# Group 0's queries projected in one piece, and small work moved between GpSimd, ScalarE and SyncE, in an attention and mixture-of-experts kernel

## The chip, the cores and the metric

One Trainium2 chip, eight NeuronCores in two dies of four. Each core runs the same program on one sequence of the batch; the cores exchange nothing. The time is device microseconds of the slowest core, so one late core sets it.

## What is computed

A decoder layer in float32 on a batch of eight sequences of 256 tokens with 128 channels: cross-attention with 16 heads of 8 channels, then four dense experts whose outputs are mixed with softmax shares of the two best.

```python
xn = layernorm(x)
q, k, v = xn @ wq.T + bq, ctx @ wk.T + bk, ctx @ wv.T + bv     # 16 heads of 8
p = softmax(where(mask == 0, -inf, q @ k.T / sqrt(8)))
x = x + (p @ v) @ wo.T + bo
x = x + sum_e share_e(layernorm(x)) * ((silu(xn2 @ gate_e + gb_e) * (xn2 @ up_e + ub_e)) @ down_e + db_e)
```

## The kernel before

Each engine has its own program, written out by hand in order; semaphores join them. An instruction that waits holds up everything behind it on its engine.

**Start.** SyncE (SP) issues nearly all transfers on one queue (lines 208 to 224): `x`, the query and key weights, the context, the constants `cst`, the mask of query tile 0, the value weights, the mask of tile 1, `bv`, `bo`, then the experts' weights. `cst` holds the identity matrix (128 columns) and 54 columns of small constants. GpSimd sets a few buffers (lines 244 to 250) and makes the reciprocal deviations of the layer norm with `pow` (line 254). VectorE makes the normalised `xn` in two tiles of 128 tokens (line 459). TensorE runs 20 matmuls on a constant to keep itself busy (line 733), then transposes each `xn` tile against the identity (line 728); VectorE copies each result to `xnT` (line 482).

**Projections.** The 16 heads lie in four groups. For `n` = 1 (keys, from the context) and `n` = 0 (queries, from `xnT`) and each group `g`, ScalarE has copied the weights four times side by side into `wqk` (line 318, one 512-column copy per `n`); TensorE projects (line 723) in the order `PROJ`; ScalarE makes the low rows `qkhi` (line 327) from the result; VectorE subtracts and packs (`pack`, line 469). Query group 0 is cut: its first 128 tokens are projected third, the other 128 later (line 759, "late", with its own low rows at line 334 and packing at line 476). From packed queries `by_head` makes one masked copy per head: VectorE for group 0 of tile 0 (line 201, called at line 511), GpSimd for all others (lines 270 to 277).

**Units.** Eight units, unit `u` being query tile `u // 4` and group `u % 4`, run as a pipeline. `score(u, half)` (line 769) gives TensorE's scores of two heads; VectorE's `tops` (line 524) adds the mask and takes each row's maximum; ScalarE takes the exponentials (line 347); TensorE transposes the probabilities (line 787), VectorE and ScalarE copy them (lines 535, 354, 359), TensorE weighs the values (line 803). Between units 0 and 2 VectorE also packs the remaining groups and adds `bv` to the values in PSUM (`make_values`, line 488), and TensorE waits for that add before the second half of unit 1, whose scores go into the bank that held the values (line 772). A one-column memset of `turn` stands ahead of each unit's tops (line 519). `EARLY_WARM` constant matmuls follow the scores of units 0 and 1 (line 863).

**After the units** come the output projection, the second layer norm and the experts (lines 906 to 938): 44 steps in which TensorE is busy without a gap, and which the change does not touch.

Of the kernel before, what the change touches and what calls it, by code (L numbers as in the profile page):

```python
# [18 lines left out]
G = 4  # L19
# [35 lines left out]
def program(nc, x, ctxT, mask, wts, wo_heads, bv, bo, consts, wpair, wlast, biases, dbT, router, shares, out):  # L55
    ctx = ExitStack()
    with ctx:
# [8 lines left out]
        ident = cst[:, C_ID:C_ID + P]  # L66
# [20 lines left out]
        vaug = sb("vaug", [P, QT, HEADS, VW])  # L87
        probsum, rsum = sb("probsum", [P, DIRECT, HG]), sb("rsum", [P, DIRECT, HG])
        turn = sb("turn", [P, UNITS])
# [37 lines left out]
        xnT_bank, v_bank, warm_bank, idle_bank = bank[4], bank[3], bank[4], bank[1]  # L127
        late_bank = bank[6][:, S:S + P]
# [25 lines left out]
        s_proj, s_v, s_vaug = sem("qk_projected"), sem("v_projected"), sem("values_made")  # L154
        s_qkhi, s_pack = sem("qk_low_rows_rounded"), sem("qk_packed")
        s_late, s_late_lo, s_late_pack = sem("late_projected"), sem("late_low_rows_rounded"), sem("late_packed")
        s_warm = sem("warm_set")
# [36 lines left out]
        def width(n, g):  # L194

            return P if (n, g) == (0, 0) else S

# [9 lines left out]
        def _(sp):  # L207
# [35 lines left out]
        def _(pool):  # L243
# [21 lines left out]

            key_bias(0)
# [45 lines left out]
        def _(act):  # L312
            act.wait_ge(s_pset, 2)
            act.activation(preload[:, 0:1], one[:, :], ACT.Exp)

            act.wait_ge(s_wqkv, 16)
            for n in (1, 0):
                act.activation(wqk[:, n, :, :, :], w4[:, n, :].rearrange("p (g c) -> p g c", g=G).unsqueeze(2)
                               .to_broadcast([P, G, 4, 32]), ACT.Copy).then_inc(s_wqk, 1)
            act.wait_ge(s_cst, 16)  # L320

            def low_rows(n, g):
# [3 lines left out]
                w = width(n, g)  # L326
                act.activation(qkhi[:, g, n, 0:w], proj_bank[n, g][:, 0:w], ACT.Identity, bias=bqk_sb[:, 1, n, g:g + 1],
                               scale=cst[:, C_LO + n:C_LO + n + 1]).then_inc(s_qkhi, 1)

            def low_rows_late():  # L330

                act.wait_ge(s_late, 1)
                act.wait_ge(s_pack, packed(1, 2))
                act.activation(qkhi[:, 0, 0, P:S], late_bank, ACT.Identity, bias=bqk_sb[:, 1, 0, 0:1],
                               scale=cst[:, C_LO:C_LO + 1]).then_inc(s_late_lo, 1)

            for n, g in PROJ[0:6]:
                low_rows(n, g)
# [36 lines left out]
            for u in range(UNITS):  # L375
                exponentials(u)
                if u == 0:
                    for n, g in PROJ[6:8]:
                        low_rows(n, g)
                    low_rows_late()  # L380
# [64 lines left out]
        def _(dve):  # L445
# [19 lines left out]
            def pack(n, g):  # L465

                dve.wait_ge(s_qkhi, packed(n, g) if g < G - 1 else len(PROJ))
                w = width(n, g)
                dve.scalar_tensor_tensor(out=qkpack[:, g, n, 0:w], in0=proj_bank[n, g][:, 0:w],  # L469
                                         scalar=bqk_sb[:, 0, n, g:g + 1], in1=qkhi[:, g, n, 0:w].bitcast(F32),  # L470
                                         op0=ALU.add, op1=ALU.subtract).then_inc(s_pack, 1)

            def pack_late():

                dve.wait_ge(s_late_lo, 1)
                dve.scalar_tensor_tensor(out=qkpack[:, 0, 0, P:S], in0=late_bank, scalar=bqk_sb[:, 0, 0, 0:1],
                                         in1=qkhi[:, 0, 0, P:S].bitcast(F32),
                                         op0=ALU.add, op1=ALU.subtract).then_inc(s_late_pack, 1)

            def copy_xnT(t):  # L480
                dve.wait_ge(s_tx, t + 1)
                dve.tensor_copy(xnT[:, t * P:(t + 1) * P], xnT_bank[:, t * P:(t + 1) * P]).then_inc(s_xnT, 1)

            def make_values():
                dve.wait_ge(s_v, 1)
                dve.wait_ge(s_bv, 16)
                dve.wait_ge(s_pset, 4)
                dve.tensor_tensor(vaug[:, :, :, 0:DK], v_bank[:, 0:S].rearrange("p (t h d) -> p t h d", t=QT, d=DK),  # L488
                                  bv_sb[:, :].rearrange("p (h d) -> p h d", d=DK).unsqueeze(1)
                                  .to_broadcast([P, QT, HEADS, DK]), ALU.add).then_inc(s_vaug, 1)  # L490
# [21 lines left out]
            pack(*PROJ[3])  # L512

            def tops(u):
# [4 lines left out]
                dve.memset(turn[:, u:u + 1], 0.0)  # L519
# [50 lines left out]
            for u in range(UNITS):  # L570
                tops(u)
                if u == 0:
                    make_values()
# [3 lines left out]
                if u == 1:  # L577
# [475 lines left out]
```

## Time and profile before

| | us |
|---|---|
| median of three runs | 135.76 (135.47 to 136.21) |
| the profiled execution | 136.31 |
| its longest span, core 2 | 134.5 |
| spans of the eight cores | 132.5 to 134.5 |
| TensorE busy on core 2 | 126.8 (94%) |
| ScalarE, VectorE, GpSimd busy on core 2 | 115.5, 100.7, 99.6 |

A span runs from the first to the last instruction of one core. A timeline row gives its start and its length in microseconds from the span's start, the engine (PE is TensorE, PEld its weight loads, DVE VectorE, ACT ScalarE, POOL GpSimd, SPq SyncE's queue), the line, the operation, what is written from what is read, and in brackets the idle time before it with what ended that time. "xN" merges N instructions of one kind; the length is then from the first start to the last end, and overlapping ones show as less than N times one length.

### The profile page before, as it was taken

The numbers are of one execution on the slowest core, as the hardware profiler recorded it, in microseconds if no ns is written. First come the engines' busy times: TensorE is split into PE (matmuls) and PEld (weight loads), VectorE is DVE, ScalarE is ACT, GpSimd is POOL, SyncE is SP. The second block draws the span as 40 slices with busy tenths as digits, with TensorE's granted clock in tenths as the row PEclk, the third lists the DMA queues.
The fourth block names the chain that finished last, engine by engine and source line by source line (L and its number), as shares of the span: only waits on it lengthen the run. The fifth ranks groups of instructions, "written<-read, shape, count | busy, mean of one in ns | idle before, by whom it ended". The sixth has DMA issues, their size and how long they took to land.

```text
span 134.5 us, 3227 instructions; the slowest of 8 cores (132.5 to 134.5 us)
## 1 busy us (share of the span) xinstructions
PE 126.8 (94%) x1103; PEld 119.0 (89%) x1103; DVE 100.7 (75%) x286; ACT 115.5 (86%) x250; POOL 99.6 (74%) x74
## 2 busy tenths in 40 slices
PE   7995699999889999999999999999999999999990
PEld 5683588877679999999999999999999999999990
DVE  0696989996536898886867689779686876967682
ACT  4569689995559999999999999999999999999750
POOL 3444699993307999998998888999887899898200
PEclk9999779999999999999999999999999999999999
DMA  2618971344000777777459998666777666200001
GB/s 92 149 20 262 259 254 41 92 121 136 9 0 5 189 158 217 182 195 220 116 150 177 288 277 267 175 215 143 205 197 174 212 149 214 91 0 0 5 0 39
DMA packets 8800, 19.14 MB, mean 142 GB/s; under 512 B 1224, under 2 KB 3024, under 8 KB 8784
## 3 DMA queue, kind: packets, MB, share of 16 engines
q1 hardware_dynamic: 8784, 18.94, 51.1%
q8 instruction: 9, 0.15, 0.6%
q14 instruction: 7, 0.06, 0.2%
HBM read 18.80 MB, written 0.14 MB: 141 GB/s over the span
## 4 chain that ended last, share of the span: by engine, by line
PE 84%; DVE 5%; DMA 4%; SPq 2%; issue 2%; POOL 1%; ACT 0%
PE bank L906 15%; PE bank L909 15%; PE bank L907 15%; PE bank L933 8%; PE bank L926 7%; PE bank L927 7%; PE bank L787 5%; DMA bv_sb<-in_bv 4%; PE bank L803 3%; PE bank L775 3%; DVE bank L524 1%; DVE qkpack L469 1%; POOL qhead L201 1%; PE bank L937 0%; PE bank L842 0%
## 5 line engine op out<-in xcount | busy, mean ns | idle before, releaser
L289 POOL TENSOR_TENSOR wlo<-wraw,whi 128x768 fp32r<-128x768 f32 (+1 forms) x44 | 80.9, 1841 | 12.8 <-ACT whi L424 11.8
L673 DVE SCALAR_TENSOR_TENSOR bank<-bank,wbias,gact 128x256 f32<-128x256 f32 x84 | 37.3, 488 | 20.9 <-ACT gact L402 20.9
L906 PE MATMUL bank<-xhi,whi 128*128 128x256 f32 x172 | 48.7, 283 | 0.4 <-ACT xhi L367 0.4
L909 PE MATMUL bank<-xlo,whi 128*128 128x256 f32 x172 | 48.3, 281 | 0.0
L907 PE MATMUL bank<-xhi,wlo 128*128 128x256 f32 x172 | 48.2, 281 | 0.0
L402 ACT ACTIVATE gact<-bank,wbias 128x256 f32<-128x256 f32 x88 | 37.4, 483 | 3.8 <-PE bank L909 2.2
L424 ACT ACTIVATE whi<-wraw 128x768 fp32r<-128x768 f32 (+1 forms) x41 | 35.2, 858 | 0.1
L906 PEld LDWEIGHTS bank<-xhi,whi 128*128 128x128 f32 x172 | 32.3, 188 | 0.6 <-ACT xhi L367 0.6
L909 PEld LDWEIGHTS bank<-xlo,whi 128*128 128x128 f32 x172 | 32.6, 189 | 0.0
L907 PEld LDWEIGHTS bank<-xhi,wlo 128*128 128x128 f32 x172 | 32.3, 188 | 0.0
L690 DVE TENSOR_TENSOR hlo<-bank,hhi 128x512 fp32r<-128x512 f32 x40 | 27.3, 683 | 0.2
L418 ACT ACTIVATE hhi<-bank 128x512 fp32r<-128x512 f32 x40 | 24.5, 612 | 0.0
L926 PE MATMUL bank<-hhi,whi 128*128 128x256 f32 x84 | 22.0, 284 | 0.0
L927 PE MATMUL bank<-hhi,wlo 128*128 128x256 f32 x84 | 22.0, 282 | 0.0
L933 PE MATMUL bank<-hlo,whi 128*128 128x256 f32 x84 | 17.3, 283 | 0.0
L927 PEld LDWEIGHTS bank<-hhi,wlo 128*128 128x128 f32 x84 | 16.0, 190 | 0.0
L926 PEld LDWEIGHTS bank<-hhi,whi 128*128 128x128 f32 x84 | 15.8, 188 | 0.0
L347 ACT ACTIVATE prob<-bank,negtop 128x256 f32<-128x256 f32 x32 | 13.2, 481 | 0.7 <-DVE negtop L524 0.7
L524 DVE CUSTOM_DVE_ANT_0 bank<-bank,maskb 128x256 f32<-128x256 f32 x32 | 12.8, 449 | 0.6 <-PE bank L775 0.6
L933 PEld LDWEIGHTS bank<-hlo,whi 128*128 128x128 f32 x84 | 13.1, 189 | 0.0
L775 PE MATMUL bank<-qkpack,qhead 128*128 128x256 f32 x32 | 8.5, 355 | 2.6 <-DVE vaug L488 1.4
L201 POOL TENSOR_TENSOR qhead<-qkpack,cst 128x512 fp32r<-128x512 f32 x7 | 7.1, 1044 | 4.7 <-DVE qkpack L469 4.7
(123 smaller groups left out, 138.6 us busy)
## 6 DMA issues: line engine op xcount, KB each, us to landing
wraw<-in_wpair SPq DMA_DIRECT2D x40, 384.0 KB, 3.8
wraw<-in_wlast SPq DMA_DIRECT2D x4, 320.0 KB, 3.1
mixb<-shares SPq DMA_DIRECT2D x1, 512.0 KB, 7.2
mask_sb<-in_mask SPq DMA_DIRECT2D x2, 128.0 KB, 3.6
x<-in_x SPq DMA_DIRECT2D x1, 128.0 KB, 2.4
w<-in_wts SPq DMA_DIRECT2D x1, 128.0 KB, 2.3
ctx_sb<-in_ctxT SPq DMA_DIRECT2D x1, 128.0 KB, 3.2
w<-in_wts SPq DMA_DIRECT2D x2, 64.0 KB, 6.1
```

What stands on the lines that cost most here:

```text
L289: pool.tensor_tensor(lo[:, 0:w], raw[:, 0:w], hi[:, 0:w].bitcast(F32), ALU.subtract).then_inc(s_w, 1)
L402: ins = act.activation(gact[m % 2][0:rows, c * S:(c + 1) * S], gate_bank[m % 2][0:rows, c * S:(c + 1) * S], ACT.Silu, bias=wbias[0:rows, e ...
L418: act.activation(hhi[m % HID_RING][:, :], up_bank[m % UP_RING][:, :], ACT.Copy).then_inc(s_hhi, 1)
L424: act.activation(whi[m % SPLIT_RING][:, 0:w], wraw[m % RAW_RING][:, 0:w], ACT.Copy).then_inc(s_wha, 1)
L673: ins = dve.scalar_tensor_tensor(out=dst, in0=src, scalar=bias, in1=gate, op0=ALU.add, op1=ALU.mult)
L690: dve.tensor_tensor(hlo[m % HID_RING][:, :], up_bank[m % UP_RING][:, :], hhi[m % HID_RING][:, :].bitcast(F32), ALU.subtract).then_inc(s_hl ...
L906: pe.matmul(dst, hi, xhi[:, :], start=True, stop=False)
L907: pe.matmul(dst, lo, xhi[:, :], start=False, stop=False)
L909: return pe.matmul(dst, hi, xlo[:, :], start=False, stop=True)
L926: pe.matmul(dst, hi[:, at[c]], high[c], start=(pair, c) == (0, 0), stop=False)
L927: pe.matmul(dst, lo[:, at[c]], high[c], start=False, stop=False)
L933: ins = pe.matmul(dst, hi[:, at[c]], low[c], start=False, stop=False)
```

## The change

The identity gets a buffer of its own, made by GpSimd. The other 54 columns of constants are loaded by a transfer that ScalarE issues. `bv` moves one transfer forward on SyncE's queue, which no longer carries the constants. The weight copies of ScalarE are split: group 0 of keys, group 0 of queries, the other keys, and, behind the low rows of the first two projections, the other queries. Queries of group 0 are projected in one piece, second in the order; the late projection, its low rows and its packing go. The two transpositions of `xn` write two PSUM banks, the first ahead of the first projection. ScalarE copies the raw values out of PSUM, and GpSimd adds `bv` to that copy; TensorE's second half of unit 1 waits for the copy. GpSimd's mask of tile 1 moves behind the heads of group 3. The `turn` memsets go. One warm matmul fewer at the front, ten in place of two after unit 1's scores.

```diff
-PROJ = [(1, 0), (1, 1), (0, 0), (0, 1), (1, 2), (0, 2), (1, 3), (0, 3)]
+PROJ = [(1, 0), (0, 0), (1, 1), (0, 1), (1, 2), (0, 2), (1, 3), (0, 3)]
 DIRECT = 2
-FRONT_WARM, GAP_WARM, EARLY_WARM, TAIL_WARM = 20, 1, 2, 8
+FRONT_WARM, GAP_WARM, EARLY_WARM, TAIL_WARM = 19, 1, (2, 10), 8
...
-        ident = cst[:, C_ID:C_ID + P]
+        ident_sb = sb("ident_sb", [P, P])
+        ident = ident_sb[:, :]
...
-        xnT_bank, v_bank, warm_bank, idle_bank = bank[4], bank[3], bank[4], bank[1]
-        late_bank = bank[6][:, S:S + P]
+        xnT_bank, v_bank, warm_bank, idle_bank = [bank[4], bank[5]], bank[3], bank[4], bank[1]
...
             sp.dma_start(x0[:, :, :], x.rearrange("(t p) c -> p t c", p=P)).then_inc(s_x, 16)
             sp.dma_start(w4[:, 0:2, :], wts[:, 0:2, :]).then_inc(s_wqkv, 16)
             sp.dma_start(ctx_sb[:, :], ctxT).then_inc(s_ctx, 16)
-            sp.dma_start(cst[:, :], consts).then_inc(s_cst, 16)
             by_tile = mask.rearrange("(t p) k -> p t k", p=P)
             sp.dma_start(mask_sb[:, 0, :], by_tile[:, 0, :]).then_inc(s_mask, 16)
             sp.dma_start(w4[:, 2:3, :], wts[:, 2:3, :]).then_inc(s_wv, 16)
+            sp.dma_start(bv_sb[:, :], bv.partition_broadcast(P)).then_inc(s_bv, 16)
             sp.dma_start(mask_sb[:, 1, :], by_tile[:, 1, :]).then_inc(s_mask1, 16)
-            sp.dma_start(bv_sb[:, :], bv.partition_broadcast(P)).then_inc(s_bv, 16)
             sp.dma_start(bo_sb[:, :], bo.partition_broadcast(P)).then_inc(s_bo, 16)
...
+            pool.affine_select(ident, one[:, :].to_broadcast([P, P]), pattern=[[-1, P]], compare_op=ALU.is_equal, fill=0.0, base=0,
+                               channel_multiplier=1).then_inc(s_ident, 1)
...
+            def make_values():
+
+                pool.wait_ge(s_vcopy, 1)
+                pool.wait_ge(s_bv, 16)
+                pool.wait_ge(s_pset, 4)
+                pool.tensor_tensor(vaug[:, :, :, 0:DK], values[:, :].rearrange("p (t h d) -> p t h d", t=QT, d=DK),
+                                   bv_sb[:, :].rearrange("p (h d) -> p h d", d=DK).unsqueeze(1)
+                                   .to_broadcast([P, QT, HEADS, DK]), ALU.add).then_inc(s_vaug, 1)
 
             key_bias(0)
             for r in range(2):
@@ -271,8 +276,8 @@
                 pool.wait_ge(s_pack, packed(0, g))
                 by_head(pool, g, 0, HG, 0).then_inc(s_qhp, 1)
                 if g == 1:
-                    key_bias(1)
-            pool.wait_ge(s_late_pack, 1)
+                    make_values()
+            key_bias(1)
             for g in range(G):
                 by_head(pool, g, 0, HG, 1).then_inc(s_qhp, 1)
...
             act.activation(preload[:, 0:1], one[:, :], ACT.Exp)
+            act.dma_start(cst[:, C_LO:C_ALL], consts[:, C_LO:C_ALL]).then_inc(s_cst, 16)
+
+            def copy_weights(n, g0, g1):
+
+                act.activation(wqk[:, n, g0:g1, :, :], w4[:, n, 32 * g0:32 * g1].rearrange("p (g c) -> p g c", c=32).unsqueeze(2)
+                               .to_broadcast([P, g1 - g0, 4, 32]), ACT.Copy).then_inc(s_wqk, 1)
 
             act.wait_ge(s_wqkv, 16)
-            for n in (1, 0):
-                act.activation(wqk[:, n, :, :, :], w4[:, n, :].rearrange("p (g c) -> p g c", g=G).unsqueeze(2)
-                               .to_broadcast([P, G, 4, 32]), ACT.Copy).then_inc(s_wqk, 1)
+            copy_weights(1, 0, 1)
+            copy_weights(0, 0, 1)
+            copy_weights(1, 1, G)
             act.wait_ge(s_cst, 16)
...
-            def low_rows_late():
...
-            for n, g in PROJ[0:6]:
+            low_rows(*PROJ[0])
+            low_rows(*PROJ[1])
+            copy_weights(0, 1, G)
+            for n, g in PROJ[2:4]:
+                low_rows(n, g)
+            act.wait_ge(s_v, 1)
+            act.activation(values[:, :], v_bank[:, 0:S], ACT.Copy).then_inc(s_vcopy, 1)
+            for n, g in PROJ[4:6]:
                 low_rows(n, g)
...
-            def pack_late():
...
-                dve.tensor_copy(xnT[:, t * P:(t + 1) * P], xnT_bank[:, t * P:(t + 1) * P]).then_inc(s_xnT, 1)
...
-            def make_values():
...
+                dve.tensor_copy(xnT[:, t * P:(t + 1) * P], xnT_bank[t][:, 0:P]).then_inc(s_xnT, 1)
...
+            for t in range(QT):
+                copy_xnT(t)
             dve.wait_ge(s_cst, 16)
-            copy_xnT(0)
             pack(*PROJ[0])
-            copy_xnT(1)
-            for n, g in PROJ[1:3]:
-                pack(n, g)
+            pack(*PROJ[1])
 
             dve.wait_ge(s_pack, packed(0, 0))
             for j in range(0, HG, 2):
                 by_head(dve, 0, j, j + 2, 0).then_inc(s_qhd, 1)
+            pack(*PROJ[2])
             pack(*PROJ[3])
 
...
-                dve.memset(turn[:, u:u + 1], 0.0)
...
                 tops(u)
-                if u == 0:
-                    make_values()
                 if u < 2:
                     for n, g in PROJ[4 + 2 * u:6 + 2 * u]:
                         pack(n, g)
-                if u == 1:
-                    pack_late()
...
-                pe.transpose(xnT_bank[:, t * P:(t + 1) * P], xn[:, t, :], ident).then_inc(s_tx, 1)
+                pe.transpose(xnT_bank[t][:, 0:P], xn[:, t, :], ident).then_inc(s_tx, 1)
...
             pe.wait_ge(s_warm, 1)
             keep_warm(FRONT_WARM, warm_bank)
+            pe.wait_ge(s_ident, 1)
+            transpose_xn(0)
             pe.wait_ge(s_wqk, 1)
             pe.wait_ge(s_ctx, 16)
             project(*PROJ[0])
-            pe.wait_ge(s_cst, 16)
-            transpose_xn(0)
+            transpose_xn(1)
+            keep_warm(GAP_WARM, idle_bank)
+            pe.wait_ge(s_wqk, 2)
+            pe.wait_ge(s_xnT, 2)
             project(*PROJ[1])
-            keep_warm(GAP_WARM, idle_bank)
-            pe.wait_ge(s_xnT, 1)
-            transpose_xn(1)
-            pe.wait_ge(s_wqk, 2)
+            pe.wait_ge(s_wqk, 3)
             project(*PROJ[2])
+            pe.wait_ge(s_wqk, 4)
+            project(*PROJ[3])
             pe.wait_ge(s_wv, 16)
             for kt in range(QT):
                 ins = pe.matmul(v_bank[:, kt * P:(kt + 1) * P], ctx_sb[:, kt * P:(kt + 1) * P], w4[:, 2, :],
                                 start=True, stop=True)
             ins.then_inc(s_v, 1)
-            keep_warm(GAP_WARM, idle_bank)
-            pe.wait_ge(s_xnT, 2)
-            project(*PROJ[3])
-
             pe.wait_ge(s_pack, packed(1, 0))
-            pe.matmul(late_bank, wqk[:, 0, 0, :, :].rearrange("p q c -> p (q c)"), xnT[:, P:S],
-                      start=True, stop=True).then_inc(s_late, 1)
             project(*PROJ[4])
...
                 if (u, half) == (1, 1):
-                    pe.wait_ge(s_vaug, 1)
+                    pe.wait_ge(s_vcopy, 1)
...
                 if u < 2:
-                    keep_warm(EARLY_WARM, warm_bank)
+                    keep_warm(EARLY_WARM[u], warm_bank)
```

Not shown: the half width of query group 0's buffers (`width`) and the semaphores of the late projection go, and the functions whose first line alone stands here as removed (`low_rows_late`, `pack_late`, VectorE's `make_values`) go whole.

## Rows read from the trace of the kernel before

**Rows 1.** Cores view: spans and granted clocks of cores 0, 2 and 3.

```profile
core 0: 132.5 us, clock 1.000
...
core 2: 134.5 us, clock 0.987
...
core 3: 132.7 us, clock 1.000
```

**Rows 2.** Core 2, DMA issues: KB each, us from issue to landing.

```profile
bv_sb<-in_bv SPq DMA_DIRECT2D x1, 64.0 KB, 7.9
```

**Rows 3.** Core 2, timeline: start us, us, engine, line, operation, [idle before <-releaser].

```profile
12.02 0.42 DVE L488 TENSOR_TENSOR vaug<-bank,bv_sb 128x256 f32<-128x256 f32 x1 [1.08 <-issue]
...
16.69 0.80 PE L775 MATMUL bank<-qkpack,qhead 128*128 128x256 f32 x2
```

**Rows 4.** Core 2, one stretch: busy us per engine, then PEclk, DMA share, GB/s.

```profile
16.00:18.00 2.00, 1.89 (x10) 1.49 (x8) 1.81 (x12) 1.53 (x5) 2.00 (x3) 0.50 0.90 290
```

**Rows 5.** Core 2, timeline of the start and the projections.

```profile
3.93 1.07 POOL L254 TENSOR_TENSOR rstd<-mv,expo 128x1 f32<-128x1 f32 x2 [2.15 <-DVE mv L455]
...
5.09 0.67 PE L723 MATMUL bank<-ctx_sb,wqk 128*128 128x256 f32 x2
...
6.45 0.33 PE L728 MATMUL bank<-cst,xn 128*128 128x128 f32 x1
...
6.86 0.28 DVE L482 COPY xnT<-bank 128x128 f32<-128x128 f32 x1
...
9.23 0.59 PE L723 MATMUL bank<-xnT,wqk 128*128 128x256 f32 x2
...
9.66 0.59 PE L723 MATMUL bank<-ctx_sb,wqk 128*128 128x256 f32 x2
...
12.85 0.39 PE L733 MATMUL bank<-warm 128*128 128x256 bf16 x2
```

**Rows 6.** Core 3, timeline of the start.

```profile
4.85 1.15 ACT L318 ACTIVATE wqk<-w 128x512 f32<-128x512 f32 x2 [2.63 <-DMA w<-in_wts]
...
5.52 0.34 DVE L459 TENSOR_SCALAR xn<-x,mv,rstd 128x128 f32<-128x128 f32 x1 [0.31 <-POOL rstd L254]
...
5.53 0.70 PE L723 MATMUL bank<-ctx_sb,wqk 128*128 128x256 f32 x2 [0.43 <-ACT wqk L318]
...
6.33 0.57 ACT L327 ACTIVATE qkhi<-bank,cst 128x256 fp32r<-128x256 f32 x1 [0.34 <-PE bank L723]
```

**Rows 7.** Core 4, timeline of the start.

```profile
5.82 0.80 PE L723 MATMUL bank<-ctx_sb,wqk 128*128 128x256 f32 x2 [0.50 <-DMA ctx_sb<-in_ctxT]
...
6.46 0.27 PE L728 MATMUL bank<-cst,xn 128*128 128x128 f32 x1
```

**Rows 8.** Core 0, timeline from the first unit's tops to unit 3.

```profile
9.44 0.43 DVE L524 CUSTOM_DVE_ANT_0 bank<-bank,maskb 128x256 f32<-128x256 f32 x1
...
10.11 0.56 ACT L327 ACTIVATE qkhi<-bank,cst 128x256 fp32r<-128x256 f32 x1 [0.45 <-PE bank L723]
...
10.57 1.56 ACT L347 ACTIVATE prob<-bank,negtop 128x256 f32<-128x256 f32 x4
...
10.93 0.42 DVE L488 TENSOR_TENSOR vaug<-bank,bv_sb 128x256 f32<-128x256 f32 x1
...
11.27 0.87 DVE L469 SCALAR_TENSOR_TENSOR qkpack<-bank,cst,qkhi 128x256 fp32r<-128x256 f32 x2
...
13.32 0.51 PE L775 MATMUL bank<-qkpack,qhead 128*128 128x256 f32 x2 [1.17 <-POOL qhead L201]
...
15.60 0.51 PE L775 MATMUL bank<-qkpack,qhead 128*128 128x256 f32 x2 [0.67 <-POOL qhead L201]
...
16.15 0.43 DVE L524 CUSTOM_DVE_ANT_0 bank<-bank,maskb 128x256 f32<-128x256 f32 x1
```

**Rows 9.** Core 2, groups by line and form to 38 us: xcount | busy us, mean ns.

```profile
L387 ACT ACTIVATE inverse<-bank 128x256 f32<-128x256 f32 x1 | 0.4, 384 | 0.7 <-PE bank L812 0.7
...
L282 POOL TENSOR_TENSOR xb<-x,bo_sb 128x256 f32<-128x256 f32 x1 | 0.7, 737 | 0.0
```

More of the change, by code:

```diff
@@ L86, in program @@
         qhead = sb("qhead", [P, G, HG, S], F32R)
-        vaug = sb("vaug", [P, QT, HEADS, VW])
+        values, vaug = sb("values", [P, S]), sb("vaug", [P, QT, HEADS, VW])
         probsum, rsum = sb("probsum", [P, DIRECT, HG]), sb("rsum", [P, DIRECT, HG])
-        turn = sb("turn", [P, UNITS])
         negtop = [sb(f"negtop{r}", [P, HG]) for r in range(4)]
@@ L153, in program @@
         s_wqk, s_tx, s_xnT = sem("wqk_copied"), sem("xn_transposed"), sem("xnT_copied")
-        s_proj, s_v, s_vaug = sem("qk_projected"), sem("v_projected"), sem("values_made")
+        s_proj, s_v, s_vcopy, s_vaug = sem("qk_projected"), sem("v_projected"), sem("values_copied"), sem("values_made")
         s_qkhi, s_pack = sem("qk_low_rows_rounded"), sem("qk_packed")
-        s_late, s_late_lo, s_late_pack = sem("late_projected"), sem("late_low_rows_rounded"), sem("late_packed")
-        s_warm = sem("warm_set")
+        s_warm, s_ident = sem("warm_set"), sem("identity_made")
         s_qhd, s_qhp = sem("qhead_made_vector"), sem("qhead_made_pool")
@@ L325, in low_rows @@
                 act.wait_ge(s_proj, packed(n, g) if g < G - 1 else len(PROJ))
-                w = width(n, g)
-                act.activation(qkhi[:, g, n, 0:w], proj_bank[n, g][:, 0:w], ACT.Identity, bias=bqk_sb[:, 1, n, g:g + 1],
+                act.activation(qkhi[:, g, n, :], proj_bank[n, g], ACT.Identity, bias=bqk_sb[:, 1, n, g:g + 1],
                                scale=cst[:, C_LO + n:C_LO + n + 1]).then_inc(s_qkhi, 1)
-            def low_rows_late():
[L332 to L335, printed above, removed]
-            for n, g in PROJ[0:6]:
+            low_rows(*PROJ[0])
[6 more added lines that the diff above has]
+            for n, g in PROJ[4:6]:
                 low_rows(n, g)
@@ L379, in _ @@
                         low_rows(n, g)
-                    low_rows_late()
                 if 1 <= u <= SCALAR_HALVES:
@@ L467, in pack @@
                 dve.wait_ge(s_qkhi, packed(n, g) if g < G - 1 else len(PROJ))
-                w = width(n, g)
-                dve.scalar_tensor_tensor(out=qkpack[:, g, n, 0:w], in0=proj_bank[n, g][:, 0:w],
-                                         scalar=bqk_sb[:, 0, n, g:g + 1], in1=qkhi[:, g, n, 0:w].bitcast(F32),
+                dve.scalar_tensor_tensor(out=qkpack[:, g, n, :], in0=proj_bank[n, g],
+                                         scalar=bqk_sb[:, 0, n, g:g + 1], in1=qkhi[:, g, n, :].bitcast(F32),
                                          op0=ALU.add, op1=ALU.subtract).then_inc(s_pack, 1)
-            def pack_late():
[L475 to L478, printed above, removed]
             def copy_xnT(t):
                 dve.wait_ge(s_tx, t + 1)
-                dve.tensor_copy(xnT[:, t * P:(t + 1) * P], xnT_bank[:, t * P:(t + 1) * P]).then_inc(s_xnT, 1)
-            def make_values():
[L485 to L490, printed above, removed]
+                dve.tensor_copy(xnT[:, t * P:(t + 1) * P], xnT_bank[t][:, 0:P]).then_inc(s_xnT, 1)
             dve.wait_ge(s_x, 16)
@@ L721, in project @@
             def project(n, g):
-                moving, w = ctx_sb if n else xnT, width(n, g)
-                pe.matmul(proj_bank[n, g][:, 0:w], wqk[:, n, g, :, :].rearrange("p q c -> p (q c)"), moving[:, 0:w],
+                pe.matmul(proj_bank[n, g], wqk[:, n, g, :, :].rearrange("p q c -> p (q c)"), (ctx_sb if n else xnT)[:, :],
                           start=True, stop=True).then_inc(s_proj, 1)
@@ L798, in weigh_values @@
                     pe.wait_ge(s_pack, len(PROJ))
-                    pe.wait_ge(s_late_pack, 1)
                     pe.wait_ge(s_vaug, 1)
```

2 lines of the change are left out of this document (removed).

## The prediction

> **What bounds the kernel now.** Spans first, then the slowest core's late transfer, then its timeline. The spans [rows 1] show core 2 slowest at 134.5 us, and the only one of the three with a visibly lower mean clock. The profiled execution took 136.31 us, 1.8 more than that span, so I add 1.8 to the slowest span; it stands 0.4% above the 135.76 median of the runs shown. The bound is about 0.68 us wide: 0.5% is what a measurement of this kernel can tell from no change, so "same" is 135.08 to 136.44.
>
> On core 2 `bv` takes 7.9 us to land [rows 2]. VectorE stands 1.08 us in front of the values' add until 12.02 [rows 3]; behind it are two packings and the tops of unit 1, and TensorE's second half of unit 1 waits for the same add. Unit 3's first score comes at 16.69 [rows 3] against 15.60 on core 0 [rows 8]. From there core 0 needs 132.5 − 15.60 = 116.9 us to the end, core 2 needs 117.8; the extra 0.9 is the stretch with a granted clock of 0.50, the lower level of 1.2 GHz, that follows its stall [rows 4]. Core 0 had no such wait: its add begins with no idle time [rows 8]. So the start of unit 3's scores decides, and 116.9 of the same work follows it. I price the change by that start.
>
> **The change, part by part.** I follow one core from T, the start of the second transposition of `xn`.
>
> *What opens T.* Today the first transposition waits for the constants. Afterwards its identity comes from GpSimd, one warm matmul fewer stands ahead, and the order is transposition 0, project (1,0), transposition 1. Core 2's projection starts at 5.09 [rows 5]; I leave it there, since ctx opens it. A projection holds TensorE 0.43 us (9.23 to 9.66 [rows 5]), so T = 5.52. On core 3 `x` is late: `xn` tile 0 is ready at 5.52 + 0.34 = 5.86 [rows 6], which the wait for constants used to hide. The transposition now goes ahead of the projection; I give it 0.2 (half the columns of a 0.43 projection; its row of 0.33 [rows 5] is the upper end, 0 the lower). The projection moves from 5.53 to about 6.10 and T is 6.53. On core 4 ctx opens the projection at 5.82 and TensorE is free at 6.46 [rows 7]: T = 6.46.
>
> *T to L, the start of group 0's query low rows on ScalarE.* Transposition to copy 0.41 (6.45 to 6.86 [rows 5]), copy 0.28 [rows 5], hand-over 0.04 (score ends 16.11, tops start 16.15 [rows 8]), then projection to low rows 0.80 (5.53 to 6.33 [rows 6]): L = T + 1.53. Both `xn` copies must now be done before queries are projected, where 128 tokens sufficed; this is what "at once" costs.
>
> *L to the first tops.* Here I see the new wait. ScalarE runs low rows (0,0), and only behind them the copy of the three other groups' query weights; project (0,1) waits for that copy, and on TensorE's in-order queue the value matmuls, project (1,2) and the scores of unit 0 stand behind it. Low rows occupy ScalarE 0.46 (10.11 to 10.57 [rows 8]). The 384-column copy is not in the trace: 0.384 for 256 columns [rows 9] plus the hand-over is 0.42, and 0.68 passes from the start of a 512-column copy to TensorE (4.85 to 5.53 [rows 6]); I take the middle, 0.55. Project (0,1) therefore starts at L + 1.01. Three blocks of 0.43 follow (a projection, the four value matmuls with the same columns, a projection), then 0.55 from score to tops (15.60 to 16.15 [rows 8]): tops at L + 2.85. Before, all weights were copied ahead of the first low rows, and project (0,1) and the value matmuls were done when the query heads were.
>
> *First tops to unit 3's scores.* Core 0 takes 15.60 − 9.44 = 6.16 [rows 8]. The values' add leaves VectorE: 11.27 − 10.93 = 0.34 saved [rows 8]. The late packing leaves too, but it lies behind the packing that GpSimd waits for, so it gains nothing for unit 3. The `turn` memsets leave; two fall in this stretch, and I bound them at 0 to 0.1 and take 0. So 5.82.
>
> Sum: unit 3's scores at T + 1.53 + 2.85 + 5.82 = T + 10.20. Core 2: 15.72, span 132.6, its stall and clock loss gone. Core 3: 16.73, span 133.6, against 132.7 before [rows 1]. Core 4: 16.66, span 133.6. The slowest span goes from 134.5 to 133.6; 136.31 − 0.9 = **135.4 us**. Most of what the stall gives back on one core is handed out again on the others.
>
> *Edits at no cost, with their cover.* **GpSimd's identity** must fit the 2.15 us that GpSimd idles ahead of the deviations [rows 5]; an add of twice the columns takes 0.74 [rows 9]. **ScalarE's issue** of the constants lies between its warm-up activation and the landing of the weights; only ScalarE's weight copies queue behind it, and they wait for that landing anyway. SP issues one transfer fewer, so wv, mask 1 and everything behind gain a place or keep theirs, and `bv` gains two. Mask 1 is now needed later. **ScalarE's copy of the values** stands behind low rows (0,1) and delays low rows (1,2), (0,2) and the first exponentials by at most 0.38 [rows 9]; those packings run only after unit 0's tops, 1.49 long (9.44 to 10.93 [rows 8]), which cover it. **GpSimd's add**, 0.74 as for the residual bias [rows 9], 1.1 if its strided rows are slow, falls between the heads of groups 1 and 2, where TensorE itself idled 1.17 for GpSimd [rows 8]. If `bv` is as late as 12.02 there, group 2's heads wait: core 2 would lose some 0.6 and still not be slowest. **The mask of tile 1** moves behind group 3's heads and so ahead of unit 4's; that leaves unit 4 no slack, and I allow 0.1. **Ten warm matmuls**: two take at most 0.39 [rows 5], so eight more at most 1.56, in an idle stretch of 1.17 [rows 8]; at worst 0.39 of unit 2, which VectorE's two packings mostly cover.
>
> Unknowns together: copy ±0.13, transposition ±0.2, memsets −0.1, mask and warm matmuls +0.4. So 134.9 to 136.2 for this case.
>
> **The rivals.**
>
> *Faster: no core starts late.* With the constants off SP's queue, `x` and ctx might land on every core as on core 2; core 3's late `x` may be this execution's chance. Then all have T near 5.52: 132.6 + 1.8 = 134.4. For it: cores differ in T by one us from landings alone [rows 5 to 7]. Against: `x` and ctx stand ahead of the constants in the queue, which never held them up.
>
> *Slower: TensorE's clock.* Its place is the front: TensorE now idles while the second copy of `xn` is made (about 0.7 us), and again from project (1,1) to L + 1.01 (about 0.9). If the granted clock falls there to 1.2 GHz, as it did after core 2's stall [rows 4], the three blocks of 0.43 double, 1.3 more, and if the low level lasts into the units another 0.9: 136.7 to 137.6. It decides from the point where these two gaps are enough for the clock to fall. Against: core 0 waited 1.17 and 0.67 [rows 8] and kept its clock at 1.000 [rows 1]; ten warm matmuls guard the stretch behind.
>
> *The stall stays.* If `bv` lands no earlier, the wait changes engine only, from VectorE to GpSimd, and with it the 0.9 of clock may stay: near today's 136.3.
>
> *Slower: GpSimd's identity.* Any time beyond the 2.15 of idle [rows 5] delays the deviations, both transpositions and all behind them, one for one; an identity of 3.2 us would give 136.4. No GpSimd row of this stretch is near that. The Trainium skill, "GPSIMD Engine Reference", section 2.1, states that the first call to a freshly loaded kernel pays about 6 us of loading; by an estimate from that page, were the identity such a call, the time would be about 139. The trace speaks against it, as `pow` there runs twice in 1.07 us, the first time included [rows 5].
>
> **How the numbers follow.** The forecast's case gets 0.50, of it 0.04 below 135.08; the early start 0.23; the clock 0.14; the stall that stays 0.10, half of it above 136.44; the identity 0.03. Faster: 0.23 + 0.04 = 0.27. Slower: 0.14 + 0.05 + 0.03 = 0.22. Same: 0.51. The range takes in the early start at 134.4 and the lower half of the clock case: 134.3 to 136.9.
>
> **What would show it.** Right: no VectorE wait ahead of packings (1,2); TensorE idle nearly 1 us until project (0,1), released by ScalarE's weight copy; first tops about 2.85 us behind the low rows of (0,0); unit 3's scores 5.8 us behind those tops; all granted clocks near 1.000; the slowest core one whose `x` or ctx landed late. Wrong: first tops near 9.5 on most cores (the early start or a copy that does not hold TensorE), clocks below 1 between 7 and 12 us, GpSimd busy with the identity beyond 4 us, or GpSimd idle ahead of the values' add.

## The result, and the profile after

The changed kernel took 137.73 us (median of four executions, 137.23 to 138.36) beside 135.99 for the kernel before on the same chip: 1.0141 of it, 95% interval 1.009 to 1.0193. The forecast was 135.4, with a range up to 136.9. Two later measurements, on two chips, gave less: 1.0057 (1.0019 to 1.0095) and 1.0035 (1.0011 to 1.0058). So the change loses 0.4 to 0.6% in the later two, and lost about 0.9% more in the first. These are two losses with two causes. A ratio leaves out executions more than 1.5% over a kernel's fastest; in one experiment below, h3_warm17, these are seven of twelve, so its ratio says too little.

The profiled execution took 137.23 us. Its spans in the view of the cores, beside [rows 1]:

```profile
core 0: 135.5 us, clock 1.000
...
core 2: 133.6 us, clock 1.000
core 3: 135.1 us, clock 1.000
core 4: 133.6 us, clock 1.000
core 5: 135.1 us, clock 1.000
```

Core 2, slowest before, has lost its stall and 0.9 us, and yet the kernel is slower, because cores 0, 3 and 5 went from under 133 to over 135. First a core that nothing disturbs: core 2's timeline (start, duration, engine, line, operation; in brackets the idle time before it and what ended it), to be read beside [rows 3, 5]:

```profile
1.88 0.29 POOL L245 TENSOR_SCALAR_AFFINE_SELECT ident_sb<-one 128x128 f32<-128x128 f32 x1
...
5.12 0.45 PE L715 MATMUL bank<-ident_sb,xn 128*128 128x128 f32 x1
...
5.78 0.67 PE L710 MATMUL bank<-ctx_sb,wqk 128*128 128x256 f32 x2 [0.21 <-DMA ctx_sb<-in_ctxT]
...
6.28 0.27 PE L715 MATMUL bank<-ident_sb,xn 128*128 128x128 f32 x1
...
7.03 0.67 PE L710 MATMUL bank<-xnT,wqk 128*128 128x256 f32 x2 [0.37 <-DVE xnT L483]
...
7.74 0.56 ACT L337 ACTIVATE qkhi<-bank,cst 128x256 fp32r<-128x256 f32 x1 [0.62 <-PE bank L710]
8.20 0.51 ACT L324 ACTIVATE wqk<-w 128x384 f32<-128x384 f32 x1
...
8.77 0.70 PE L710 MATMUL bank<-xnT,wqk 128*128 128x256 f32 x2 [0.63 <-ACT wqk L324]
...
9.53 1.05 DVE L477 SCALAR_TENSOR_TENSOR qkpack<-bank,cst,qkhi 128x256 fp32r<-128x256 f32 x2
...
9.99 0.82 PE L759 MATMUL bank<-qkpack,qhead 128*128 128x256 f32 x4
...
10.73 0.43 DVE L516 CUSTOM_DVE_ANT_0 bank<-bank,maskb 128x256 f32<-128x256 f32 x1 [0.15 <-PE bank L759]
...
11.74 0.73 POOL L267 TENSOR_TENSOR vaug<-values,bv_sb 128x256 f32<-128x256 f32 x1
...
12.64 1.29 PE L720 MATMUL bank<-warm 128*128 128x256 bf16 x10
...
16.55 0.51 PE L759 MATMUL bank<-qkpack,qhead 128*128 128x256 f32 x2 [0.66 <-POOL qhead L195]
```

The chain that the prediction wrote down is there link by link: the second transposition (T) at 6.28, low rows of (0,0) (L) at 7.74, project (0,1) at 8.77 behind ScalarE's weight copy, first tops at 10.73, unit 3's scores at 16.55, which is T + 10.27. GpSimd's identity is hidden at 1.88, and its add at 11.74 waits for nothing.

Now TensorE on core 0, the slowest:

```profile
5.48 0.45 PE L715 MATMUL bank<-ident_sb,xn 128*128 128x128 f32 x1 [0.30 <-DVE xn L468]
6.39 1.19 PE L710 MATMUL bank<-ctx_sb,wqk 128*128 128x256 f32 x2 [0.46 <-DMA ctx_sb<-in_ctxT]
7.37 0.42 PE L715 MATMUL bank<-ident_sb,xn 128*128 128x128 f32 x1
7.59 0.42 PE L720 MATMUL bank<-warm 128*128 128x256 bf16 x1
8.27 1.19 PE L710 MATMUL bank<-xnT,wqk 128*128 128x256 f32 x2 [0.26 <-DVE xnT L483]
9.25 1.03 PE L710 MATMUL bank<-ctx_sb,wqk 128*128 128x256 f32 x2
10.53 0.70 PE L710 MATMUL bank<-xnT,wqk 128*128 128x256 f32 x2 [0.25 <-ACT wqk L324]
```

From the projection at 6.39 to the transposition behind it 0.98 us pass, against 0.50 on core 2: TensorE works at half the pace until about 10 us. The view of the stretches gives a granted clock of 1.00 there, but 1.19 us is also what this projection takes on a core of another run at a granted clock of 0.50 (h3, core 0, below), so I take it for the lower level of 1.2 GHz. Unit 3's scores come at 18.31, 1.76 behind core 2's. Of this, 0.61 is ctx (6.39 against 5.78), 0.48 the projection at half pace, and 0.67 the same between T and unit 3 (10.94 against 10.27). Core 3 says the same: 0.38 (there the projection waits for the copy of the weights and not for ctx), 0.48 and 0.68 make its 1.54.

Core 6 is another case: its front runs at full pace, unit 3's scores come at 16.50, and its span is 134.7 because TensorE later waits 1.0 us, in the experts, for GpSimd's low rows of a weight (`wlo`, line 294). So behind the units TensorE is not without a gap on every core.

Why is the pace low on only part of the cores? Core 4 paused too, and longer:

```profile
0.95 3.75 PE L720 MATMUL bank<-warm 128*128 128x256 bf16 x19 [0.95 <-POOL warm L237]
5.13 0.30 PE L715 MATMUL bank<-ident_sb,xn 128*128 128x128 f32 x1 [0.43 <-DVE xn L468]
5.83 0.67 PE L710 MATMUL bank<-ctx_sb,wqk 128*128 128x256 f32 x2 [0.40 <-DMA ctx_sb<-in_ctxT]
```

Its 19 warm matmuls took 3.75 us in place of the 4.24 of core 5: its pace had doubled before they ended. There the pauses of 0.43 and 0.40 cost no pace. On core 5 a pause of 0.33 came while the pace was still low:

```profile
5.26 0.45 PE L715 MATMUL bank<-ident_sb,xn 128*128 128x128 f32 x1
6.04 1.19 PE L710 MATMUL bank<-ctx_sb,wqk 128*128 128x256 f32 x2 [0.33 <-DMA ctx_sb<-in_ctxT]
```

and the pace stayed low until about 10 us. A pause is not the whole rule: core 2 paused 0.21 behind the same 4.24 us and had the full pace at 5.78. The Trainium skill, "TensorE: Matmul & The Clock Gate", section "What's actually happening", says that "the default state is throttled, and activity releases the throttle"; the trace agrees: every core begins at the low pace, and what is lost here is a rise that came late (1.19 us against 0.67), not a fall.

### The profile page after: what moved, and what is told of

Its sections match the earlier page's. It is cut to its first block, busy times and chain, and to the rows that moved or that the text cites. A ratio compares the mean times of both kernels' runs of the same rounds, so it can differ in the third digit from the quotient of the medians.

```text
span 135.5 us, 3234 instructions; the slowest of 8 cores (133.6 to 135.5 us)
## 1 busy us (share of the span) xinstructions
PE 127.9 (94%) x1107; PEld 119.2 (88%) x1107; DVE 100.0 (74%) x276; ACT 115.0 (85%) x252; POOL 100.6 (74%) x76
## 4 chain that ended last, share of the span: by engine, by line
PE 86%; DVE 3%; DMA 3%; POOL 2%; issue 2%; ACT 1%; SPq 1%; DVEq 0%; POOLq 0%
PE bank L889 15%; PE bank L892 15%; PE bank L890 15%; PE bank L916 7%; PE bank L909 7%; PE bank L910 7%; PE bank L771 5%; PE bank L786 3%; DMA ctx_sb<-in_ctxT 3%; PE bank L759 3%; PE bank L710 3%; POOL qhead L195 2%; DVE bank L516 1%; DVE qkpack L477 1%; PE bank L920 0%
## 5 line engine op out<-in xcount | busy, mean ns | idle before, releaser
L771 PE MATMUL bank<-ident_sb,prob 128*128 128x128 f32 x64 | 9.5, 274 | 0.1
```

## The experiments

Sixteen runs followed, in four groups of four; those of a group shared one chip and its runs of the kernel before, and three chips were used. Some are repeats: f1 and h1 are the changed kernel, h2 is e1, g4 is f4 and h4 is g3. The table gives the median time of all executions, then, of the executions that the ratio compares, the ratio to before, the median span over all cores, the median of the slowest cores, and how many spans lie over 134.5 us. For before these are 132.6 to 132.7, 133.3 to 133.5, and 6 of 976.

```
label              time     ratio (95%)               median   slowest  >134.5
changed, first     137.73   1.0141 (1.0090, 1.0193)   133.8    136.0     9/32
e1_warm23          135.95   1.0055 (1.0021, 1.0088)   133.7    134.25    2/96
e2_consts_sp       135.63   1.0026 (0.9995, 1.0056)   133.4    133.8     0/88
e3_copy_first      135.40   0.9998 (0.9969, 1.0027)   133.1    133.65    1/96
e4_before_bv       135.12   1.0001 (0.9967, 1.0035)   132.6    133.2     1/96
f1_after_again     135.91   1.0057 (1.0019, 1.0095)   133.6    134.2     4/88
f2_warm14          137.89   1.0186 (1.0160, 1.0213)   135.05   136.1    27/48
f3_three           135.50   1.0021 (0.9993, 1.0050)   133.0    133.75    1/96
f4_not_at_once     135.17   0.9990 (0.9955, 1.0025)   132.5    133.4     0/88
g1_old_order       135.00   0.9999 (0.9965, 1.0034)   132.8    133.2     1/88
g2_old_order_warm  135.20   0.9991 (0.9967, 1.0016)   132.8    133.35    0/80
g3_consts_sp       134.57   0.9965 (0.9943, 0.9987)   132.35   132.7     0/88
g4_f4_again        134.97   0.9981 (0.9947, 1.0015)   132.5    132.9     0/72
h1_after_third     135.74   1.0035 (1.0011, 1.0058)   133.5    133.95    2/96
h2_warm23_again    135.90   1.0050 (1.0028, 1.0072)   133.5    134.15    4/96
h3_warm17          137.81   1.0080 (1.0046, 1.0114)   133.4    134.8     4/40
h4_best_again      134.58   0.9948 (0.9922, 0.9974)   132.3    132.8     0/88
```

### The low pace at the front

Four runs change only the number of warm matmuls ahead of the first transposition (23 in e1 and h2, 14 in f2, 17 in h3), and f1 and h1 are the changed kernel again:

```
-FRONT_WARM, GAP_WARM, EARLY_WARM, TAIL_WARM = 19, 1, (2, 10), 8
+FRONT_WARM, GAP_WARM, EARLY_WARM, TAIL_WARM = 23, 1, (2, 10), 8
```

> The changed kernel with 23 warm matmuls at the front in place of 19. Clock theory: in the changed kernel TensorE pauses between the first transposition and the projection of group 0's keys, and on cores 0, 3 and 5 its matmuls still ran at the lower level until 10 us (a query projection of 1.19 us against 0.67 on core 2). Four more warm matmuls keep it busy until about 6 us, so that no core or hardly any shows a projection of 1.19 behind 7 us; the slowest span falls from 135.5 to between 133.8 and 134.5, the time to about 136. Rival (the time was lost by late transfers alone): the projections of 1.19 become rarer but the slowest span stays above 135, the time near 137.5.

> The changed kernel itself, on the chip of the three runs beside it. Clock theory: two cores or so of each execution still run at the lower level until 10 us and have spans over 134.5; the others 133.3 to 134.0; the time 136.5 to 138, 1.0 to 1.6% over before. Rival (the first chip's transfers were late by chance): the spans over 134.5 are as rare as with 23 warm matmuls (2 of 96) and the time is 136 or less.

> The changed kernel with 14 warm matmuls at the front in place of 19; they end near 3.9 us and TensorE is idle until the first transposition, some 1.2 us. Clock theory: six cores or more now have a query projection of 1.19 us behind 7 us and spans of 134.8 to 136.5; the median core rises from 133.6 to about 135.3 and the time to about 138. Rival (the clock rises by itself and the pause does not matter): spans as in the changed kernel with 19.

> The changed kernel once more, beside 17 and 23 warm matmuls on the same chip. So far it was 1.0141 of before with 9 of 32 spans over 134.5, then 1.0057 with 4 of 88; the loss on every core, 0.9 on the median core, was there both times. Clock theory: the ratio follows the share of spans over 134.5; with a share near 5% it is 1.005 to 1.007, with a share of 25% 1.012 or more.

> The changed kernel with 23 warm matmuls at the front, as e1_warm23, now on one chip with the kernel that it is compared with. Clock theory: spans over 134.5 in at most 2% of the cores; the slowest core's median at 134.2, time 135.9, whatever the share in h1_after_third. Rival: the four matmuls put the first transposition off and nothing is gained, the same share and the same time as h1_after_third.

> The changed kernel with 17 warm matmuls at the front. With 14 the share of spans over 134.5 was 27 of 48, with 19 4 of 88. Clock theory: a share between, 15 to 40%, and a time of 136.8 to 137.6, since one such core among the eight sets the time. Rival: 17 are as good as 19, time 136.

Fewer warm matmuls give more slow cores: 27 of 48 spans over 134.5 with 14, 19 of 96 with 17 (over all twelve executions), and 4 of 88 and 2 of 96 with 19. A span over 134.5 is not always a low pace: of the twelve such spans in the profiled executions of the changed kernel and of these counts, eleven have a projection of group 0's queries of 1.19 us, and the twelfth is core 6 above. f2 and h3 came as the clock theory said, f2 at 137.89 and h3 with a share of 20%. With 14, two cores of one execution show it side by side. Core 0:

```profile
5.30 0.45 PE L715 MATMUL bank<-ident_sb,xn 128*128 128x128 f32 x1 [1.18 <-DVE xn L468]
...
7.44 1.19 PE L710 MATMUL bank<-xnT,wqk 128*128 128x256 f32 x2 [0.26 <-DVE xnT L483]
```

and core 3:

```profile
4.80 0.30 PE L715 MATMUL bank<-ident_sb,xn 128*128 128x128 f32 x1 [0.69 <-DVE xn L468]
...
6.59 0.67 PE L710 MATMUL bank<-xnT,wqk 128*128 128x256 f32 x2 [0.37 <-DVE xnT L483]
```

Core 0 has a span of 136.1, core 3 one of 133.1. That the number of warm matmuls decides how many cores are slow is shown, and that one such core among eight sets the time (137.6 to 138.1 in every execution with 14). Fewer of them shorten the warm-up and lengthen the pause behind it; which of the two counts was not separated.

On ten of the eleven the pace rose late. On one it fell, core 0 of h3's profiled execution (the last row is a stretch: busy us per engine, then granted clock, DMA share, GB/s):

```profile
5.03 0.30 PE L715 MATMUL bank<-ident_sb,xn 128*128 128x128 f32 x1 [0.57 <-DVE xn L468]
...
6.30 0.67 PE L710 MATMUL bank<-ctx_sb,wqk 128*128 128x256 f32 x2 [0.97 <-DMA ctx_sb<-in_ctxT]
...
7.55 1.19 PE L710 MATMUL bank<-xnT,wqk 128*128 128x256 f32 x2 [0.37 <-DVE xnT L483]
7.50:10.00 2.50, 2.23 (x5) 1.36 (x6) 1.06 (x3) 1.35 (x4) 0.69 (x3) 0.50 0.72 119
```

Here TensorE had the full pace, idled 0.57, 0.97 and 0.37 us, and went on at a granted clock of 0.50; the span is 136.5.

f1 was expected at 136.5 or more and came at 135.91, as its rival said. The expected gain of 23 over 19 was not there either: on one chip 1.0050 against 1.0035, with 4 of 96 spans over 134.5 against 2. That is h2's rival: the four matmuls also put the first projection off, from 5.42 to 5.60 on the median core of the profiled executions. Why the first measurement had 9 of 32 with the same 19 stays open. Its ctx landed late, 4.0 us after issue on the mean of the cores against 3.7 and 3.5 in f1 and h1, and each late ctx lengthens the pause; but that is one profiled execution.

### The loss on every core

With few slow cores the changed kernel's median span is still 133.5 to 133.6, 0.9 over before. e3 copies the query weights earlier:

```
             copy_weights(1, 1, G)
+            copy_weights(0, 1, G)
...
             low_rows(*PROJ[1])
-            copy_weights(0, 1, G)
```

> The changed kernel with ScalarE's copy of the other groups' query weights ahead of its first low rows. Theory of the step from the low rows to the first tops: TensorE's wait for that copy ahead of the projection of group 1's queries (0.63 us of idle time on core 2) goes, the first tops come 2.0 to 2.2 us behind the start of group 0's query low rows in place of 2.99, and every core's span falls by 0.7 to 0.9; an undisturbed core then has 132.8. The time falls by the same 0.8, to about 136.9, as the low clock on some cores stays. Rival: the heads on VectorE and GpSimd end last there, the tops move by less than 0.3 and the time stays at 137.7.

The median core gained 0.4 to 0.5, the first tops on core 2 0.41 (9.95 is L + 2.58): half of what the theory said, and the time fell to 135.40 where 136.9 was expected, since it had few slow cores. Its core 2:

```profile
7.37 1.47 ACT L338 ACTIVATE qkhi<-bank,cst 128x256 fp32r<-128x256 f32 x3 [0.63 <-PE bank L710]
...
7.60 0.59 PE L710 MATMUL bank<-xnT,wqk 128*128 128x256 f32 x2
...
8.97 0.83 PE L759 MATMUL bank<-qkpack,qhead 128*128 128x256 f32 x4
...
9.17 0.87 DVE L477 SCALAR_TENSOR_TENSOR qkpack<-bank,cst,qkhi 128x256 fp32r<-128x256 f32 x2
...
9.95 0.42 DVE L516 CUSTOM_DVE_ANT_0 bank<-bank,maskb 128x256 f32<-128x256 f32 x1
```

TensorE no longer waits, and its first scores start 1.60 behind L, not 2.25; but VectorE has two packings, (1,1) and (0,1), between the query heads and the tops, as in the changed kernel. There the tops waited only 0.15 for TensorE behind them, so VectorE was next in line. g1 therefore puts (1,1) back ahead of (0,0) on TensorE, ScalarE and VectorE, with all weights copied ahead of the low rows and queries still projected at once; g2 adds two warm matmuls behind the first transposition:

```
-PROJ = [(1, 0), (0, 0), (1, 1), (0, 1),
+PROJ = [(1, 0), (1, 1), (0, 0), (0, 1),
...
-            pack(*PROJ[0])
-            pack(*PROJ[1])
+            for n, g in PROJ[0:3]:
+                pack(n, g)
...
-            pack(*PROJ[2])
             pack(*PROJ[3])
```

> The changed kernel, group 0's queries still projected at once, but with the keys of group 1 projected, rounded and packed ahead of them as before (order (1,0), (1,1), (0,0), (0,1)), and all query weights copied ahead of the low rows. Order theory: what is lost is not the projection at once but its place as second, which puts the weight copy and the packing of (1,1) between the low rows of (0,0) and the first tops; the first tops come 2.2 to 2.4 us behind the start of those low rows (2.99 in the changed kernel, 2.56 with the copy alone moved), the median core falls from 133.6 to 132.6 and the time to about 135.0. Rival (both copies of xn ahead of the query projection are the loss): the median core stays at 133.0 as with the copy alone, the time at 135.4.

> As g1_old_order, with two more warm matmuls on TensorE between the first transposition and the projection of group 0's keys, where it waits for ctx or the weight copy. Clock theory: fewer spans over 134.5 than g1_old_order has, the median core within 0.1 of it, the time 0.1 to 0.3 lower. Rival: the two matmuls stand in front of the projection and cost 0.2 on every core, the time rises by as much.

The median core is 132.8. On core 3 of g1 only one packing is left between heads and tops:

```profile
8.43 0.76 DVE L195 TENSOR_TENSOR qhead<-qkpack,cst 128x256 fp32r<-128x256 f32 x2
...
9.11 0.48 DVE L474 SCALAR_TENSOR_TENSOR qkpack<-bank,cst,qkhi 128x256 fp32r<-128x256 f32 x1
9.57 0.43 DVE L512 CUSTOM_DVE_ANT_0 bank<-bank,maskb 128x256 f32<-128x256 f32 x1
```

The two extra warm matmuls changed nothing that can be seen. f3 joins e1, e2 and e3:

> The changed kernel with three edits together: 23 warm matmuls at the front, the constants issued by SyncE behind ctx, and the copy of the other groups' query weights ahead of ScalarE's first low rows. If the three losses are separate: the copy ahead alone gave a median core of 133.1, constants by SyncE take off up to 0.3, and no core is left at the lower level: median core 132.7 to 133.0, slowest 133.3, time 135.0 to 135.3, equal to before within 0.3%. If VectorE, which packs two projections ahead of the first tops, ends last there, nothing is gained over the copy ahead alone: median core 133.1, time 135.4.

Its median of 133.0 is e3's within 0.1, but f3 does not decide between the two: its 23 warm matmuls hold TensorE, so that the first projection starts without idle time at 5.86 on the median core, against 5.53 in e3, although ctx lands no later (3.5 us after issue against 3.6). f4, and g4 once more, is the kernel before with everything of the change except the projection at once, its order, its two banks, the split weight copies, the warm counts and the removal of the `turn` memsets; of its diff against before:

```
-            pe.wait_ge(s_cst, 16)
+            pe.wait_ge(s_ident, 1)
...
+            act.activation(values[:, :], v_bank[:, 0:S], ACT.Copy).then_inc(s_vcopy, 1)
...
-                if u == 0:
-                    make_values()
```

> The kernel before with every part of the change but one: identity by GpSimd, 54 constants by ScalarE, values copied by ScalarE and bv added by GpSimd, bv earlier, the mask of tile 1 later; but group 0's queries are still projected in two halves, in the old order, with 20 and 2 warm matmuls and all weights copied first. Theory (the projection at once and what goes with it cost the time, and the rest gains): VectorE's add of the values is gone, 0.34 us, and the stall for bv too; median core 132.0 to 132.4, slowest 132.8, time 134.3 to 134.8, 0.4 to 0.7% under before. Rival (ScalarE's copy of the values or GpSimd's add is what costs): median core 133 or more, time 135.5 or more.

> f4_not_at_once once more, beside the three others on this chip. Median core 132.5, slowest 133.4, time 0.999 of before within 0.004, if its first result holds; it is what g1_old_order and g3_consts_sp are compared with.

Median 132.5: no loss, and 0.1 to 0.2 under before where 0.34 was expected. The median core thus goes from 133.5 (changed) to 133.1 (weights copied first), 132.8 (old order too) and 132.5 (not at once), with before within 0.1 on every chip. The profiled executions give the same steps without the scatter of the landings. Medians in us, the first column on the cores whose first projection takes under 0.72 us (within 0.05 of each other but for one core of e4 at 4.05), the second on all eight:

```
                       first projection to first tops   first tops to unit 3's tops
before, bv moved (e4)               3.86                         6.70
f4                                  3.95                         6.37
g1                                  4.21                         6.36
e3                                  4.54                         6.35
changed (f1)                        4.96                         6.36
```

The 0.34 that VectorE's add was expected to save is there, in every kernel without it. The changed kernel loses 1.10 ahead of the first tops: 0.42 by the place of the weight copy (e3), 0.33 by the place of (1,1) (g1), 0.26 between g1 and f4, and 0.09 that f4 has too. The 0.26 belongs to the projection at once together with the two banks, the order of the transpositions, the memsets and the warm counts, which were not tested one by one. From unit 3's tops to the end it is another 0.1 (116.5 against 116.4), so 0.86 in all, the loss of the median core.

### The constants and bv

> The changed kernel with the 54 constants issued by SyncE behind ctx, as the constants were before, and not by ScalarE. Queue theory: the transfer issued by ScalarE at 0.99 us is served beside x, the weights and ctx and makes the latter two late; without it the weights land 2.2 to 3.9 us after issue (2.3 to 4.4 in the changed kernel) and ctx 3.1 to 4.0 (3.7 to 4.5), the projection of group 0's keys starts at 5.1 to 5.8, the median span of the cores falls by 0.4 and the time by 0.5 to 1. Rival (the landings differ from execution to execution whatever the queue): landings as in the changed kernel, the time within 0.4 of it, near 137.7.

> f4_not_at_once (every part of the change but the projection at once) with the 54 constants issued by SyncE behind ctx. Queue theory: ctx lands 3.4 to 3.5 us after issue on the mean of the cores (3.6 to 3.7 with the transfer by ScalarE), and the median core is 0.15 to 0.3 lower than g4_f4_again's. Rival: ctx and the median core are equal within 0.1.

> g3_consts_sp again: every part of the change but the projection at once, with the 54 constants issued by SyncE. Median core 132.35, slowest 132.7, time 0.9965 of before within 0.003, if its first result holds.

All three move one transfer back to SyncE, e2 in the changed kernel, g3 and h4 in f4:

```
-            act.dma_start(cst[:, C_LO:C_ALL], consts[:, C_LO:C_ALL]).then_inc(s_cst, 16)
+            sp.dma_start(cst[:, C_LO:C_ALL], consts[:, C_LO:C_ALL]).then_inc(s_cst, 16)
```

g3's ctx lands 3.4 us after issue on the mean of the cores, g4's 3.8, and the median core falls by 0.15. Over the profiled executions, ctx has a mean of 3.5 in the six whose constants SyncE issues and 3.7 in the twelve where ScalarE does; their ranges overlap (3.4 to 3.6, 3.4 to 4.1). e2's median core came 0.1 to 0.2 under the changed kernel's where 0.4 was expected. The queue theory is likely, but g3 against g4 (0.9965 and 0.9981) is inside both intervals. The Trainium skill, "DMA: Bandwidth & Descriptors", section "Issuing engines are not separate DMA queues", says that transfers started by different engines run on the same 16 DMA engines and interleave; 3.7 against 3.5 fits that. g3 and h4, one kernel on two chips, are the only ones whose interval lies below 1, at 134.57 and 134.58.

e4 is the kernel before with bv issued ahead of mask 1:

> The kernel before with one line moved: bv is issued ahead of the mask of tile 1. Stall theory: VectorE's wait for bv (1.08 us on core 2 of the profiled execution of before) is shorter than 0.4 on every core, the slowest span is 133.3 to 133.9, set by a core with late x or ctx, and the time is 0.3 to 0.8 below before's, near 135.2. Rival: bv lands as late as before, since its place in the queue is not what makes it late, and the time is before's within 0.2.

In the profiled execution no core has the stall, as core 2's row shows, which has no idle time in front of it:

```profile
10.64 0.42 DVE L488 TENSOR_TENSOR vaug<-bank,bv_sb 128x256 f32<-128x256 f32 x1
```

and the time did not move: 1.0001, with an interval that leaves no room for a gain of 0.9 us (0.7%). The stall of [rows 3] was real in that execution, but so late a core is rare, whatever makes it late: 6 of 976 spans of before lie over 134.5, where core 2 stood, and with those that the ratio leaves out 13 of 133 executions have one or two cores between 134.5 and 136, too few to move a median.

## Why the prediction was wrong

**What bounds the kernel: wrong step.** The forecast made core 2's stall the bound and counted its 0.9 us as the gain. e4 takes it away and gains nothing that can be measured. The median of before's slowest cores is 133.3 to 133.5; 134.5 was one execution's chance. Against 133.4 the forecast's own span of 133.6 would have meant no gain at all. The working itself held the loss: it put core 3 from 132.7 to 133.6, and 0.9 is what the median core lost. Only the number that it was set against made it a gain. What sets the slowest core is not transfers alone: in the profiled executions core 6 of before (133.8) and the slowest cores of f4 (core 7, 133.8) and h1 (core 1, 134.1) wait 0.5, 0.8 and 0.5 us in the experts for GpSimd's `wlo`, a wait that the forecast's equal work behind unit 3 did not have. That the later times of 135.91 and 135.74 lie so near 135.4 is luck: the kernel before took 135.51 and 135.24 there, so the change lost where the forecast had a gain.

**T.** The forecast let T on the slowest core be 6.53. In f1 it was 6.52 at the latest; in the first measurement it was 7.37. On core 2 it came at 6.28, not 5.52, since ctx landed 3.9 us after issue, not 3.2 as in the execution of [rows 5]: one early landing had been taken as given. The distance from the projection to T is 0.50, not 0.43. That ScalarE's issue of the constants costs nothing is doubtful (g3).

**T to unit 3: right sum, one cause missing.** T + 10.27 against T + 10.20. The wait for the weight copy, the three blocks, the 5.82 behind the tops (measured 5.82), the copy of 384 columns with its hand-over (0.57, from 8.20 to 8.77, against 0.55) all came. The 2.85 from L to the tops was 2.99, and the 1.53 from T to L was 1.46. Missing was VectorE, 0.15 behind as the next limit; the expectation drawn from the working promised 0.7 or more for an earlier copy, where e3 gave 0.41.

**The low clock: the second wrong step.** The forecast's sum put nothing for it; the rival had a chance of 0.14, as a fall in the gaps behind T. It came in another place and by another way. In the trace nothing falls; on cores 0, 3 and 5 the pace had not risen when TensorE paused, ahead of the projection of group 0's keys. The evidence against it, waits of 1.17 and 0.67 that core 0 survived [rows 8], came from after the rise. The sign that the forecast named for it, a clock below 1 between 7 and 12 us, did not show: the granted clock reads 1.00 there on core 0. Its price of 1.3 to 2.2 was near: 0.48 + 0.67 up to unit 3 on core 0, and 2.5 on core 0 of f2 (136.1, against the median of 133.6), where the low stretch was longer. Among the profiled executions of the changed kernel and of the warm counts a fall shows once, on core 0 of h3.

The sum on core 0 of the profiled execution: the forecast's slowest span was 133.6, and 135.5 came. The late ctx gives 0.29 (6.39 against 6.10), the pace 1.15, the two small terms 0.14, and the end behind unit 3's scores 0.29 (117.19 against 116.9): 1.87 of 1.9.

**The other rivals.** GpSimd's identity took 0.29 us; the 6 us that the Trainium skill, "GPSIMD Engine Reference", section 2.1, states for the first call to a freshly loaded kernel do not show here. The early start (134.4) did not come: with the earliest T of f1, 5.78, the span is still 133.1. The stall did not stay.

## What to carry to other kernels

Before a stall in one profiled execution is counted as a gain, compare its core's span with the spans of all cores in the other executions: here 13 of 133 executions had so late a core, and removing the stall gained nothing. When a step moves up in an in-order queue, list on each engine what now lies between it and the next due result, also the engine that is second last. Keep TensorE free of pauses until its matmuls run at full pace: pauses of 0.4 us cost nothing after the rise on core 4, and before it they went with a loss of over 1 us on cores 0 and 5. Pauses of 0.57 and 0.97 us did bring the pace down again on core 0 of h3.

## Not expected of the hardware

The granted clock reads 1.000 for core 0 although its matmuls ran at half pace until 10 us (0.98 from one start to the next against 0.50): only the durations show the low pace at the front. And cores with the same instructions and the same data sizes differ in when the pace rises: before the 19 warm matmuls end on core 4 (3.75 us for them), behind 9 us on cores 0, 3 and 5. What sets this was not found.
